# Attention steps in halves: scores, maxima and values interleaved, values two steps back

### Which function is being tuned?

```python
xn = layernorm(x)
Q, K, V = heads(xn @ WQ + bQ), heads(xn @ WK + bK), heads(xn @ WV + bV)
scores = where(causal, Q @ K.T / sqrt(16), -1e5)
Z = softmax(scores) @ V
attn = einsum('bhsd,de->bse', Z, WO) + 16 * bO
h = gelu(xn @ W1.T + scale * (xn @ m1) + b1)      # m1, m2: outer products of 16 tokens
ffn = h @ W2.T + scale * (h @ m2) + b2
out = x + attn + ffn
```

### What was edited?

The order of TensorE's work in a step becomes: score 0, half of the jobs, score 1, first half of the values' columns, score 2, the other jobs, score 3, second half of the columns. The values are those of two steps back (`V_LAG = 2`) and not of one; the probabilities have three buffers in turn (`PRS`), no longer two. The copies of `pv` by ScalarE and the waits follow.

```diff
+V_LAG = 2
+PRS = V_LAG + 1
...
-        pr = [[sb(f"pr{p}{v}", [P, 2, CH]) for v in range(2)] for p in range(2)]
+        pr = [[sb(f"pr{p}{v}", [P, 2, CH]) for v in range(PRS)] for p in range(2)]
...
+        def probs(n3, s):
+            return (n3 * NS + s) % PRS
...
-                            if h == 0 and (has_prev or s >= 2):
-                                act.wait_ge(pv_done, NS * n + s - 1)
+                            if h == 0 and (has_prev or s >= PRS):
+                                act.wait_ge(pv_done, NS * n + s - PRS + 1)
...
-                        if s == FIRST[c] and c > 0:
+                        if s == FIRST[c] + V_LAG - 1 and c > 0:
                             z_out(n, c - 1, has_next)
-                        if s == 0 and has_prev:
+                        if s == V_LAG - 1 and has_prev:
                             z_out(n - 1, CB - 1, True)
...
-                def values(n, r, u, s):
+                def values(n, r, u, s, piece):
                     c, j = STEPS[s]
-                    q0 = CH - width(c, j)
-                    if s == FIRST[c]:
+                    q0, q1 = max(CH - width(c, j), CH // 2 * piece), CH // 2 * (piece + 1)
+                    if s == FIRST[c] and piece == 0:
...
+                    if q0 >= q1:
+                        return
...
                     for h in range(GH):
-                        ins = pe.matmul(pv[VROWS * h:VROWS * h + VW, q0:], vq[u][:, j, h], pr[h // 2][s % 2][:, h % 2, q0:],
-                                        start=s == FIRST[c], stop=s + 1 == FIRST[c + 1])
-                    ins.then_inc(pv_done, 1)
+                        ins = pe.matmul(pv[VROWS * h:VROWS * h + VW, q0:q1], vq[u][:, j, h], pr[h // 2][probs(u, s)][:, h % 2, q0:q1],
+                                        start=s == FIRST[c] and piece == 0, stop=s + 1 == FIRST[c + 1])
+                    if piece == 1:
+                        ins.then_inc(pv_done, 1)
...
-                        for part in range(3):
-                            if part < 2:
-                                scores(n, u, s, 2 * part)
-                                scores(n, u, s, 2 * part + 1)
-                            elif s > 0:
-                                values(n, r, u, s - 1)
-                            elif has_prev:
-                                values(n - 1, r if u else r - 1, (u + 2) % 3, NS - 1)
-                            for job in jobs[(part * len(jobs) + 2) // 3:((part + 1) * len(jobs) + 2) // 3]:
+                        for part in range(2):
+                            scores(n, u, s, 2 * part)
+                            for job in jobs[(part * len(jobs) + 1) // 2:((part + 1) * len(jobs) + 1) // 2]:
                                 ring_job(job, base, k, n, None if job[0] == "z" else (u + job[2]) % 3)
                                 k += 1
+                            scores(n, u, s, 2 * part + 1)
+                            if s >= V_LAG:
+                                values(n, r, u, s - V_LAG, part)
+                            elif has_prev:
+                                values(n - 1, r if u else r - 1, (u + 2) % 3, NS + s - V_LAG, part)
```

More of the change, by code:

```diff
@@ L693, in group @@
                             pool_alone.wait_ge(exp_done, GH * (NS * n + s) + 2 * p + 2)
-                            tile = pr[p][s % 2][:, :, q0:q0 + P]
+                            tile = pr[p][probs(u, s)][:, :, q0:q0 + P]
                             nc.gpsimd.affine_select(out=tile, in_=tile, compare_op=ALU.is_ge, fill=0.0, base=0,
@@ L720, in group @@
                             act.wait_ge(sc_ready, GH * (NS * n + s) + h + 1)
-                            if h == 0 and (has_prev or s >= 2):
-                                act.wait_ge(pv_done, NS * n + s - 1)
-                            nc.scalar.activation(pr[h // 2][s % 2][:, h % 2, q0:], sc[bank(u, s, h)][:, q0:], ACT.Exp).then_inc(exp_done, 1)
-                        if s == FIRST[c] and c > 0:
+                            if h == 0 and (has_prev or s >= PRS):
+                                act.wait_ge(pv_done, NS * n + s - PRS + 1)
+                            nc.scalar.activation(pr[h // 2][probs(u, s)][:, h % 2, q0:], sc[bank(u, s, h)][:, q0:], ACT.Exp).then_inc(exp_done, 1)
+                        if s == FIRST[c] + V_LAG - 1 and c > 0:
                             z_out(n, c - 1, has_next)
-                        if s == 0 and has_prev:
+                        if s == V_LAG - 1 and has_prev:
                             z_out(n - 1, CB - 1, True)
@@ L814, in _ @@
                 groups(pe, group)
-                values(QUADS - 1, (QUADS - 1) // 3, (QUADS - 1) % 3, NS - 1)
+                for s in range(NS - V_LAG, NS):
+                    for piece in range(2):
+                        values(QUADS - 1, (QUADS - 1) // 3, (QUADS - 1) % 3, s, piece)
                 ring_job(("z", CB - 1, False), ring_base(QUADS - 1), LAST_USES, QUADS - 1, None)
```

### Where does the old version spend its time?

One profiled execution on the slowest core, in us unless ns is written; L12 is line 12 of the kernel. 1 busy time (PEld: TensorE's weight loads), 2 busy tenths in 40 slices (PEclk: granted clock), 3 DMA queues, 4 the chain that ended last, 5 costly groups with the idle time before them and its releaser, 6 DMA issues. The chain is left out here.

```text
span 2474.1 us, 77247 instructions
## 1 busy us (share of the span) xinstructions
PE 2311.9 (93%) x29024; PEld 1078.4 (44%) x29024; DVE 1672.8 (68%) x3383; ACT 1404.7 (57%) x2950; POOL 418.6 (17%) x835
## 2 busy tenths in 40 slices
PE   7995599999999999999999999999999899999999
PEld 4552133343333434334333343443433366656566
DVE  5775688888878888888888888889895111111111
ACT  4442067777767777677776777777778611111110
POOL 4551411110111101111011110111101310303000
PEclk9997599999999999999999999999999999999999
DMA  6889511212212222122121211222100221212111
GB/s 197 266 262 201 93 37 46 44 43 42 49 43 43 47 41 49 41 43 49 38 49 42 47 47 39 49 45 45 30 8 9 90 86 37 84 67 68 68 68 34
DMA packets 110873, 166.08 MB, mean 67 GB/s; under 512 B 14450, under 2 KB 90628, under 8 KB 110532
## 3 DMA queue, kind: packets, MB, share of 16 engines
q1 hardware_dynamic: 107780, 156.18, 24.5%
q0 software_dynamic: 1248, 4.28, 0.5%
q10 hardware_dynamic: 1504, 0.92, 0.1%
HBM read 100.90 MB, written 60.29 MB: 65 GB/s over the span
## 5 line engine op out<-in xcount | busy, mean ns | idle before, releaser
L723 ACT ACTIVATE pr<-sc 128x512 f32<-128x512 f32 (+3 forms) x2560 | 1181.6, 542 | 505.5 <-PE sc L766 498.8
L840 DVE CUSTOM_DVE_ANT_0 ring<-ring,mask 128x640 f32<-128x640 f32 (+7 forms) x1024 | 901.8, 909 | 96.8 <-PE ring L746 82.2
L746 PE MATMUL ring<-ks,qs 96*32 96x512 bf16 (+3 forms) x11008 | 733.1, 345 | 71.5 <-DVE mx L840 30.7
L766 PE MATMUL sc<-qs,ks 99*32 99x512 bf16 (+3 forms) x10240 | 751.9, 351 | 36.7 <-ACT pr L723 19.6
L783 PE MATMUL pv<-pr,vq 128*17 128x512 f32 (+3 forms) x5120 | 581.4, 530 | 11.1 <-POOL pr L696 11.1
L838 DVE TENSOR_REDUCE mx<-ring 128x1 f32<-128x896 f32 (+4 forms) x512 | 489.2, 955 | 81.1 <-PE ring L746 70.8
L766 PEld LDWEIGHTS sc<-qs,ks 99*32 99x32 bf16 x10240 | 260.0, 95 | 518.3 <-ACT pr L723 341.5
L696 POOL TENSOR_SCALAR_AFFINE_SELECT pr<-pr 128x256 f32<-128x256 f32 x512 | 208.3, 407 | 1429.0 <-ACT pr L723 1426.1
L746 PEld LDWEIGHTS ring<-ks,qs 96*32 96x32 bf16 x11008 | 251.1, 96 | 437.1 <-DVE mx L840 183.1
L1050 DVE TENSOR_TENSOR y<-ps_y,x_res 128x256 f32<-128x256 f32 x64 | 27.2, 425 | 438.8 <-PE ps_y L1005 438.8
L967 ACT ACTIVATE g<-ps_h,b1c 128x512 f32<-128x512 f32 x128 | 88.2, 689 | 389.0 <-PE ps_h L984 389.0
(11 more groups left out here) (64 smaller groups left out, 854.8 us busy)
## 6 DMA issues: line engine op xcount, KB each, us to landing
qk_scr<-parts SPq DMA_DIRECT2D x64, 384.0 KB, 4.8
qs<-qk_scr SPq DMA_DIRECT2D x96, 256.0 KB, 4.0
ks<-qk_scr SPq DMA_DIRECT2D x96, 256.0 KB, 4.1
v_scr<-vp SPq DMA_DIRECT2D x64, 136.0 KB, 3.2
vq<-v_scr SPq DMA_DIRECT2D x16, 544.0 KB, 3.6
x_in<-in_x SPq DMA_DIRECT2D x16, 512.0 KB, 4.0
xnT_scr<-xnT SPq DMA_DIRECT2D x16, 512.0 KB, 2.8
zn_scr<-zn SPq DMA_DIRECT2D x64, 128.0 KB, 1.8
```

Of the source, the lines that this page charges most:

```text
L723: nc.scalar.activation(pr[h // 2][s % 2][:, h % 2, q0:], sc[bank(u, s, h)][:, q0:], ACT.Exp).then_inc(exp_done, 1)
L746: ins = pe.matmul(pair[q:q + COLS, at + k1:at + k1 + w], qs[of][0:KROWS, h, t * P + q:t * P + q + COLS], ks[of][0:KROWS, h, k0 + k1:k0 + k ...
L766: ins = pe.matmul(sc[bank(u, s, h)][k:k + COLS, q0:], ks[u][:, h, j * P + k:j * P + k + COLS], qs[u][:, h, c * CH + q0:(c + 1) * CH], star ...
L840: ins = nc.vector.tensor_tensor_reduce(out=piece, in0=piece, in1=mask[:, MW - keys:MW], scale=1.0, scalar=NEG, op0=ALU.add, op1=ALU.max, a ...
```

### How long did it take before?

| what | us |
|---|---|
| time, median of 3 runs (lowest, highest) | 2477.41 (2475.45, 2480.3) |
| profiled execution: its own time | 2475.76 |
| its span | 2474.1 |
| TensorE matmul busy (share) | 2311.9 (93%) |
| VectorE busy | 1672.8 (68%) |
| ScalarE busy | 1404.7 (57%) |
| GpSimd busy | 418.6 (17%) |
| mean granted TensorE clock | 0.973 |

### What was expected?

TensorE was taken to set attention's pace (busy 383.8 of 400 us), with VectorE capping the gain: 400 us to about 380, 5% of 1600 us less group edges, about 72 us, giving 2405 us (2355 to 2462).

### What happened to the run time?

Change in run time: +0.25%.

| | before | after |
|---|---|---|
| time, us, median (lowest, highest) | 2476.93 (2474.03, 2480.3) | 2483.03 (2481.27, 2484.36) |
| ratio, 95% interval | | 1.0025 [1.0014, 1.0036] |
| profiled execution's span, us | 2474.1 | 2481.8 |
| TensorE matmuls, weight loads | 29024 each | 33120 each |
| ScalarE busy, us | 1404.7 | 1516.8 |

The account below looks back on a forecast made before the run.

Parts of the forecast that it names:

- the fourth score waits for the first exp of its own step: Attention step: the fourth score's bank wait costs 0.17 us of 2.73; 243 waits in 400 us, some 36 us, would end.
- the gain of 72 us that was forecast: Attention stage: 5% of the 1600 us of full attention steps, less something at the group edges.
- VectorE caps the gain, 400 us to become 380: Attention stage: VectorE's 352.1 us of work plus hand-over gaps, with two ring buffers, limit 400 us to about 380.
- two jobs back to back make the waits for VectorE longer: Maxima jobs in attention: TensorE-side waits of 37.4 + 14.6 us will grow, as two jobs stand back to back.
- the split of the values costs nothing in streaming: Values in attention: half a 512-wide float32 pass streams as long as a 512-wide bf16 score; nothing counted for it.
- nothing waits at the values, as they read old probabilities: Values in attention: they read probabilities two steps old, so no wait there was expected.
- The way to the other side: Attention: half-width matmuls cost 0.1 us more per piece, paired jobs stall; 640 steps, about 2520 us; slower had 0.13.

### Why was the prediction wrong?

The prediction was 2405 us (2355 to 2462) and faster with 0.82; measured were 2483.0 us, slower by 0.25% [0.14, 0.36].

Below, a gap is time between the starts of two matmuls beyond what the first needs to stream. Gaps are summed over 14 of the 16 groups of the attention stage, which took 1440.5 us before the change and 1452.0 after it.

- **Main cause of the measured outcome.** Inside the steps gains and losses cancel: 56.6 us were won ahead of the scores, and 57.4 us lost ahead of maxima jobs (31.5), values (21.9) and transposes (4.0). The largest loss is VectorE's: with its maxima work halved in both kernels, the changed one was faster by 29.8 us (2388.3 against 2418.1). The change comes out slower, and not even, by what it does at the three jumps back of the loop over groups, which the prediction did not consider: TensorE's gaps there rose from 9.2 to 19.7 us. With the loop's first instruction moved by 36 and the load of the next values issued a step earlier, and nothing else altered, the changed kernel's jump gaps were 10.0 us, its three groups with a jump took 319.0 us (334.8 without this, 320.8 before the change), and it took 2473.6 us, 0.9986 [0.9977, 0.9995] of the kernel before.
- **That the fourth score waits for the first exp of its own step, and that the new order ends this: right, and mis-sized.** The weight loads' wait for exps fell from 78.8 to 2.9 us in 400. But it was counted as half hidden, 36 us in 400, which is 130 us in the 1441 us of the 14 groups; the gaps ahead of scores were 65.2 us there and fell by 56.6. Most of such a wait lies under the matmul that still streams: in the whole stage 948 waits of 0.33 us each, 310 us, stood against these 65 us. So even with nothing lost elsewhere the gain of 72 us that was forecast was not there to be had.
- **That VectorE caps the gain, 400 us to become 380: the step that failed. The cap was named, and room was left under it that was not there.** In the 1441 us VectorE was busy 1271.5 us, 88%, which seemed to leave room for 5%; 400 us became 403. TensorE was busy 96%, and the two meet at two ring buffers: a job that comes early waits for VectorE, one that comes late leaves VectorE dry. The gaps ahead of jobs rose from 92.6 to 124.1 us. With VectorE's maxima work halved in both kernels they were alike (33.5 and 36.1). That no order could do better with two buffers is not shown.
- **That two jobs back to back make the waits for VectorE longer: right in kind.** With the jobs over four places of a step and not two the kernel took 2470.6 us, 12.4 less than the changed one, with 13.1 us less of gaps ahead of jobs. Most of the 31.5 us that these had risen stayed.
- **That the split of the values costs nothing in streaming: right.** The half of 256 columns took 0.44 us, the whole 0.86, and the streams of the 14 groups sum to 1266.6 against 1266.3 us. What the forecast missed is that the split keeps VectorE fed: with the values whole behind the last score the kernel took 2541.1 us, and VectorE waited for TensorE 222.8 us of the stage and not 127.9. It also missed that the added instructions move the loop's start (below).
- **That nothing waits at the values, as they read old probabilities: wrong.** The first values of a chunk come half a step after the last ones of the chunk before, and wait for ScalarE's copy of `pv`. The gaps ahead of values rose from 6.1 to 28.0 us. This was not on the path, though: with both halves of a chunk's first values put behind the last score of their step, 11.9 us of these gaps went, those ahead of scores and jobs rose by 16.3, and the kernel took 2484.9 us.
- **The way to the other side, weight loads of the halves not hidden and paired jobs stalling, 2520 us: not what happened.** The halves stream as fast as the whole; the kernel was slower at the jumps.

How the jumps got dearer was shown in two parts. First the place: in the changed kernel TensorE stood still again 30 instructions behind the loop's start, about 2 us at each jump. Moving the start by 36 instructions ended this and took 5.3 us of jump gaps away; moving the start of the kernel before by 224 brought it about (7.5 us more, 2490.0 us). The Trainium skill, page "Runtime: NRT & Kernel Launch", section "Instruction fetch mechanics", states that instructions are refilled in blocks of 256 and that a taken branch whose target isn't at hand stalls the engine. The traces agree: the changed kernel has 480 instructions more ahead of the loop, which by that figure, as an estimate, move its start by 224 within a block, and it is 224 that brought the second stall. Second the load: the lag of two steps holds the load of the next values back until right before the jump, so it was issued 0.3 us ahead of the jump and not 2.9, its packets lay 0.6 to 2.9 us behind the jump, and the 16 KB of instructions began at 2.3 to 2.9 us, not at 1.0. With the load one step earlier, on top of the moved start, they began at 1.0 to 1.1 us, the stall fell from 4.6 to 3.2 us, and the time from 2478.9 to 2473.6 us. That the load holds the instructions back on the DMA engines is read from these times; that moving the load ends it is measured.

Left open: how much further an even layout can go on two ring buffers. A third was not tried; beside the two, the kernel keeps three score tiles and `pv` in PSUM. The two repairs of the jump were not tried on the kernel with jobs over four places, nor the earlier load without the moved start.

### What carries over to other kernels?

Where two engines are 88 and 96% busy and share two buffers, as here, expect a wait that is taken away elsewhere to come back at the buffers, look at how evenly the hand-overs are spaced, and size the gain by gaps in the streams and not by idle times of weight loads. Before forecasting a change inside a long loop, look at the loop's jump back: here a transfer started just before it held back the engine's instructions, and instructions added ahead of the loop moved its start. The start alone was worth 0.57% in one run, so move it by itself before crediting or blaming a change for a few tenths of a per cent.

### What did the runs show of the hardware?

- A jump back of TensorE's loop over groups (10,700 to 12,300 instructions a round) left a gap of 2.9 to 3.5 us when a load of 0.54 MB was issued 2.9 us ahead of it, 4.1 to 5.3 us when it was issued 0.3 to 0.4 us ahead, and 1.6 to 2.4 us more where TensorE stood still again 13 or 30 instructions on. The loops of the other two stages (about 350 and 930 instructions a round) jump back in 0.21 to 0.25 us, with no transfer of instructions for TensorE behind the jump.
- 448 waits that had already been met, 224 instructions, changed the time of the kernel before by 0.57%, 15.4 us; 4.6 us of it lie where the waits stand.
- TensorE comes out of such a stall at the lower of its two levels, a granted clock of 0.50. The windows view of the ten microseconds around it, first after and then before, has a mean granted clock of 0.52 and 0.66; over whole stretches it is 0.99 to 1.00. Matmuls of 512 columns then follow one another by 0.43 us, not 0.21. So a jump costs more than its stall: the groups that hold the jumps took 112.1, 112.3 and 110.4 us in the changed kernel, the others 102.3, and before 107.9, 106.1 and 106.8 against 102.5.

```profile
726.00:736.00 10.00, 6.46 (x65) 2.96 (x69) 2.25 (x3) 2.88 (x5) 0.81 (x2) 0.52 0.02 5
```

```profile
727.00:737.00 10.00, 7.99 (x104) 3.68 (x104) 4.50 (x6) 4.87 (x11) 1.63 (x4) 0.66 0.01 3
```
